# Scores and attend with products of 64 rows and 32 columns, and PSUM split by pairs of token blocks

## The edit

Each product of scores and attend is split into two. The rows of the array are halved: partitions 0 to 63 hold blocks `a` = 0, 1 and partitions 64 to 127 blocks `a` = 2, 3, and since the tiles are block-diagonal each half needs only its own 32 of the 64 columns. The two halves (`g`) write different banks, so PSUM is now split by `g`, the pair of blocks, in place of `b` (scores) and `u` (attend). The number of products doubles to 128 for each phase. The first product of a scores phase for each `b`, and of each `u` of each half of attend, still takes all 128 rows. Every bank is complete only when the whole phase is, so both softmax shifts wait for the whole of the scores, and both attention transposes for the whole of attend. The layouts that the softmax and the transposes read follow.

```diff
--- before.py
+++ after.py
@@ -114,7 +114,7 @@
         key_k = sb("key_k", NB, NA, HP, NR, PAIRS)
         val = sb("val", NU, HP, NR, PAIRS)
         val_k = sb("val_k", NA, NU, HP, NR, PAIRS)
-        row_max = sb("row_max", NB, NQ * NA)
+        row_max = sb("row_max", 2, NQ * NA // 2 * NB)
         probs = sb("probs", NQ, NA, NB, H)
         row_sum = sb("row_sum", NQ, NA, NB)
         row_inv = sb("row_inv", NQ, NA, NB)
@@ -128,10 +128,12 @@
         x1T_by_u = x1T[:, :, :].rearrange("p x n -> p (x n)").rearrange("p (u b m n) -> p u b m n", u=NU, b=NB, m=KC)
         hid = sb("hid", TOK)
 
-        ps_scores = pb("ps_scores", NB, NQ, NA, H)
+        ps_scores = pb("ps_scores", 2, N)
+        score_at = ps_scores[:, :, :].rearrange("p g (q a b j) -> p g q a b j", q=NQ, a=2, b=NB)
         ps_proj = pb("ps_proj", NB, NU * F)
         ps_adapter = pb("ps_adapter", NT, N)
         ps_att = pb("ps_att", 2, N)
+        att_at = ps_att[:, :, :].rearrange("p g n -> p (g n)").rearrange("p (a u q d) -> p a u q d", a=NA, u=NU, q=NQ)
         ps_up = [ps[:, :, 0:TOK].rearrange("p b (m n) -> p b m n", m=KC) for ps in (ps_adapter, ps_proj)]
 
         style_in_sb = sem("style_in_sb")
@@ -272,6 +274,10 @@
         @block.tensor
         def _(pe):
 
+            def row_half(first, g):
+
+                return slice(0, P) if first else slice(g * 64, (g + 1) * 64)
+
             def styles(ko):
 
                 pe.wait_ge(style_in_sb, 16)
@@ -340,14 +346,17 @@
                         pe.wait_ge(dve_key_q_ready, b + 1)
                     if e >= 1:
 
-                        pe.wait_ge(probsT_ready, after(e + -1, 2, b + 1))
+                        pe.wait_ge(probsT_ready, after(e + -1, 2, 2))
                     for q in range(NQ):
                         for c in range(NC_):
-                            r = c * NQ + q
-                            last = nc.tensor.matmul(
-                                ps_scores[c * SLOTS:(c + 1) * SLOTS, b, q].rearrange("p a j -> p (a j)"),
-                                key_q[:, b, r].rearrange("p u h -> p (u h)"),
-                                key_k[:, b, :, :, r].rearrange("p a x l -> p (a x) l"), start=True, stop=True)
+                            for g in range(2):
+                                r = c * NQ + q
+                                part = row_half(q == 0 and c == 0 and g == 0, g)
+                                last = nc.tensor.matmul(
+                                    score_at[c * SLOTS:(c + 1) * SLOTS, g, q, :, b],
+                                    key_q[part, b, r].rearrange("p u h -> p (u h)"),
+                                    key_k[part, b, 2 * g:2 * g + 2, :, r].rearrange("p a x l -> p (a x) l"),
+                                    start=True, stop=True)
                     last.then_inc(scores_mm, 1)
 
             def transpose_probs(e):
@@ -356,7 +365,7 @@
                 for half in range(2):
                     for i in range(QH):
                         last = nc.tensor.transpose(
-                            ps_scores[:, half].rearrange("p q a h -> p (q a h)")[:, i * P:(i + 1) * P],
+                            ps_scores[:, half, i * P:(i + 1) * P],
                             probs[:, half * QH + i].rearrange("p a b j -> p (a b j)"), ident[:, :])
                     last.then_inc(probsT_mm, 1)
 
@@ -371,10 +380,13 @@
                     for u in range(NU):
                         for q in range(half * QH, (half + 1) * QH):
                             for c in range(NC_):
-                                last = nc.tensor.matmul(
-                                    ps_att[c * SLOTS:(c + 1) * SLOTS, u, q * KEYS:(q + 1) * KEYS],
-                                    probsT[:, q, c, u].rearrange("p b h -> p (b h)"),
-                                    val_k[:, :, u, :, c * NQ + q], start=True, stop=True)
+                                for g in range(2):
+                                    part = row_half(u == 0 and q == half * QH and c == 0 and g == 0, g)
+                                    last = nc.tensor.matmul(
+                                        att_at[c * SLOTS:(c + 1) * SLOTS, 2 * g:2 * g + 2, u, q],
+                                        probsT[part, q, c, u].rearrange("p b h -> p (b h)"),
+                                        val_k[part, 2 * g:2 * g + 2, u, :, c * NQ + q],
+                                        start=True, stop=True)
                         if half == 1:
                             last.then_inc(att_mm, 1)
 
@@ -426,7 +438,7 @@
                 pe.wait_ge(adapter_ready, after(e, 1, 1))
                 for k in range(KC):
                     for b in range(NB):
-                        last = nc.tensor.matmul(ps_scores[b * HID:(b + 1) * HID, u].rearrange("p q a h -> p (q a h)")[:, 0:P],
+                        last = nc.tensor.matmul(ps_scores[b * HID:(b + 1) * HID, u, 0:P],
                                                 w_down[:, k, :], x1T_by_u[:, u, b, k, :],
                                                 start=(k == 0), stop=(k == KC - 1))
                 last.then_inc(down_mm, 1)
@@ -554,7 +566,7 @@
 
             def exponentials(e, b):
                 act.wait_ge(shifted, after(e, 2, b + 1))
-                part = probs[:, :, :, b, :].rearrange("p q a j -> p (q a) j")
+                part = probs[:, :, 2 * b:2 * b + 2].rearrange("p q a b j -> p q (a b j)")
                 nc.scalar.activation(part, part, ACT.Exp, scale=D ** -0.5).then_inc(exps_ready, 1)
 
             def place_probs(e, half):
@@ -565,7 +577,7 @@
                 for b in range(NB):
                     last = nc.scalar.activation(
                         probsT[:, half * QH:(half + 1) * QH, :, :, b, :].rearrange("p q c u h -> p (q c u) h"),
-                        ps_scores[:, half].rearrange("p q a h -> p (q a) h"), ACT.Copy, scale=bit_mask[:, b:b + 1])
+                        ps_scores[:, half].rearrange("p (r h) -> p r h", h=H), ACT.Copy, scale=bit_mask[:, b:b + 1])
                 last.then_inc(probsT_ready, 1)
 
             def output_weights(e):
@@ -618,7 +630,7 @@
             def last_hidden(e, u):
 
                 act.wait_ge(down_mm, after(e, 1, u + 1))
-                nc.scalar.activation(hid[:, u * P:(u + 1) * P], ps_scores[:, u].rearrange("p q a h -> p (q a h)")[:, 0:P],
+                nc.scalar.activation(hid[:, u * P:(u + 1) * P], ps_scores[:, u, 0:P],
                                      ACT.Relu).then_inc(hid_ready, 1)
 
             squares(0)
@@ -792,16 +804,18 @@
                     nc.vector.transpose(val[:, u].rearrange("p x r l -> p x l r"),
                                         ps_proj[:, :, u * F:(u + 1) * F].rearrange("p b (j d) -> p d b j", d=D)).then_inc(val_ready, 1)
 
-            def softmax_shift(e, b):
-
-                dve.wait_ge(scores_mm, after(e, 2, b + 1))
-                score = ps_scores[:, b].rearrange("p q a j -> p (q a) j")
-                nc.vector.tensor_reduce(row_max[:, b], score, AX.X, ALU.max).then_inc(max_ready, 1)
-                dve.wait_ge(max_ready, after(e, 2, b + 1))
+            def softmax_shift(e, g):
+
+                dve.wait_ge(scores_mm, after(e, 2, 2))
+                score = ps_scores[:, g].rearrange("p (r j) -> p r j", j=H)
+                nc.vector.tensor_reduce(row_max[:, g], score, AX.X, ALU.max).then_inc(max_ready, 1)
+                dve.wait_ge(max_ready, after(e, 2, g + 1))
                 if e >= 1:
                     dve.wait_ge(probsT_mm, after(e - 1, 2, 2))
-                nc.vector.tensor_tensor(probs[:, :, :, b, :].rearrange("p q a j -> p (q a) j"), score,
-                                        row_max[:, b].unsqueeze(2).to_broadcast([P, NQ * NA, H]),
+                nc.vector.tensor_tensor(probs[:, :, 2 * g:2 * g + 2].rearrange("p q a b j -> p q (a b) j"),
+                                        score.rearrange("p (q r) j -> p q r j", q=NQ),
+                                        row_max[:, g].rearrange("p (q r) -> p q r", q=NQ).unsqueeze(3).to_broadcast(
+                                            [P, NQ, 2 * NB, H]),
                                         ALU.subtract).then_inc(shifted, 1)
 
             def row_sums(e):
@@ -820,9 +834,9 @@
 
             def attention_tokens(e, u):
 
-                dve.wait_ge(att_mm, after(e, 2, u + 1))
+                dve.wait_ge(att_mm, after(e, 2, 2))
                 nc.vector.transpose(att[:, :, u].rearrange("p b d h -> p d b h"),
-                                    ps_att[:, u, :].rearrange("p (q a d) -> p d a q", q=NQ, a=NA)).then_inc(att_ready, 1)
+                                    att_at[:, :, u].rearrange("p a q d -> p d a q")).then_inc(att_ready, 1)
 
             def normalise(e):
```

## The computation

```python
def modulated_linear(x, s, aff_w, aff_b, w, b):
    style = s @ aff_w.T + aff_b
    w_mod = w[None, :, :] * style[:, None, :]
    demod = jax.lax.rsqrt(jnp.sum(w_mod * w_mod, axis=2) + EPS)
    w_mod = w_mod * demod[:, :, None]
    return jnp.einsum('bni,boi->bno', x, w_mod) + b

# layer 0: F = 256, 16 heads of D = 16; each token attends over its own heads
kx = modulated_linear(x, s, k_aff_w, k_aff_b, k_w, k_b).reshape(B, N, H, D)
scores = jnp.einsum('bnhd,bnjd->bnhj', kx, kx) / math.sqrt(D)
A = jax.nn.softmax(scores, axis=-1)
out = jnp.einsum('bnhj,bnjd->bnhd', A, kx).reshape(B, N, F)
x = x + modulated_linear(out, s, o_aff_w, o_aff_b, o_w, o_b)

# layer 1: an adapter with 64 hidden values
w_down = down_project[None] * (c @ down_gamma)[:, None, :] + (c @ down_beta)[:, None, :]
act = jax.nn.relu(jnp.einsum('bsd,bdh->bsh', x, w_down))
w_up = up_project[None] * (c @ up_gamma)[:, None, :] + (c @ up_beta)[:, None, :]
x = x + (jnp.einsum('bsh,bhd->bsd', act, w_up) + x)
```

## The kernel as it stood

| | |
|---|---|
| time, median of 3 | 155.98 us (155.74 to 157.97) |
| the profiled execution | 155.67 us, its span 153.7 us |
| TensorE products busy | 138.4 us (90%), 2562 instructions |
| TensorE weight loads busy | 100.8 us (66%) |
| VectorE busy | 118.6 us (77%) |
| ScalarE busy | 107.2 us (70%) |
| GpSimd busy | 59.4 us (39%) |
| scores (L347) | 1024 products, busy 17.2 us |
| attend (L374) | 1024 products, busy 16.7 us |
| chain that ended last | PE 82%, of which L374 10% and L347 9% |
| granted clock | 0.999 |

### Its profile

One profiled execution on the slowest core, in us unless ns is written; L12 is line 12 of the kernel. 1 busy time (PEld: TensorE's weight loads), 2 busy tenths in 40 slices (PEclk: granted clock), 3 DMA queues, 4 the chain that ended last, 5 costly groups with the idle time before them and its releaser, 6 DMA issues.

```text
span 153.7 us, 5990 instructions
## 1 busy us (share of the span) xinstructions
PE 138.4 (90%) x2562; PEld 100.8 (66%) x2562; DVE 118.6 (77%) x187; ACT 107.2 (70%) x182; POOL 59.4 (39%) x71
## 2 busy tenths in 40 slices
PE   6899975876998999999999999999999999996960
PEld 3598653764486847774787578757875787564840
DVE  0040998989488979798979897999799977798541
ACT  3167337993697878886988698869986998563110
POOL 8910340550064830583058305830573057304200
PEclk9999999999999999999999999999999999999999
DMA  4920044203840774079306820682068102910304
GB/s 119 294 100 0 0 141 104 73 9 87 254 145 4 210 214 109 0 201 245 83 0 194 252 83 2 192 255 82 2 191 245 61 2 52 262 48 0 136 0 136
DMA packets 8525, 17.64 MB, mean 115 GB/s; under 512 B 1208, under 2 KB 3128, under 8 KB 8512
## 3 DMA queue, kind: packets, MB, share of 16 engines
q1 hardware_dynamic: 8080, 16.42, 38.0%
q10 hardware_dynamic: 432, 1.05, 1.7%
HBM read 9.05 MB, written 4.22 MB: 86 GB/s over the span
## 4 chain that ended last, share of the span: by engine, by line
PE 82%; DVE 8%; issue 4%; ACT 2%; DVEq 0%; POOL 0%; POOLq 0%; ACTq 0%
PE ps_proj L328 18%; PE ps_att L397 17%; PE ps_att L374 10%; PE ps_scores L347 9%; PE ps_att L389 5%; PE ps_scores L358 5%; PE ps_adapter L452 5%; PE ps_adapter L463 4%; PE ps_proj L286 2%; PE ps_att L419 2%; PE ps_adapter L296 2%; DVE key_k L784 2%; DVE keyT L765 1%; DVE att L824 1%; DVE att_n L867 1%
## 5 line engine op out<-in xcount | busy, mean ns | idle before, releaser
L705 POOL TENSOR_TENSOR key_q<-keyT,bit_mask 128x512 f32<-128x512 f32 x30 | 32.1, 1089 | 62.2 <-DVE keyT L765 62.2
L597 ACT ACTIVATE key_k<-keyT 32x512 f32<-32x512 f32 x58 | 36.5, 629 | 5.6 <-DVE keyT L765 5.1
L328 PE MATMUL ps_proj<-w_k,xT 128*128 128x256 f32 x128 | 33.3, 406 | 2.0 <-ACT ps_proj L552 2.0
L328 PEld LDWEIGHTS ps_proj<-w_k,xT 128*128 128x128 f32 x128 | 24.6, 203 | 5.6 <-issue 2.1
L397 PE MATMUL ps_att<-attT,w_o 128*128 128x512 f32 x56 | 25.8, 604 | 1.5 <-ACT attT L605 0.7
L566 ACT ACTIVATE probsT<-ps_scores,bit_mask 128x512 f32<-128x512 f32 x32 | 19.3, 681 | 1.6 <-PE ps_scores L358 1.5
L347 PE MATMUL ps_scores<-key_k,key_q 128*32 128x64 f32 x1024 | 17.2, 219 | 2.1 <-issue 1.0
L347 PEld LDWEIGHTS ps_scores<-key_k,key_q 128*32 128x32 f32 x1024 | 15.5, 108 | 4.8 <-issue 3.4
L397 PEld LDWEIGHTS ps_att<-attT,w_o 128*128 128x128 f32 x56 | 10.1, 189 | 12.7 <-issue 10.2
L374 PEld LDWEIGHTS ps_att<-val_k,probsT 128*32 128x32 f32 x1024 | 15.1, 108 | 3.4 <-issue 3.0
L374 PE MATMUL ps_att<-val_k,probsT 128*32 128x64 f32 x1024 | 16.7, 219 | 0.4 <-issue 0.4
(11 more groups left out here) (77 smaller groups left out, 190.4 us busy)
## 6 DMA issues: line engine op xcount, KB each, us to landing
xT<-in_x SPq DMA_DIRECT2D x8, 512.0 KB, 3.3
val_k<-val SPq DMA_DIRECT2D x32, 128.0 KB, 2.4
out<-out_sb SPq DMA_DIRECT2D x16, 256.0 KB, 2.8
row_bc<-batch_rows SPq DMA_DIRECT2D x8, 320.0 KB, 4.6
key_row_bc<-batch_rows SPq DMA_DIRECT2D x6, 128.0 KB, 4.4
adapter_sb<-in_adapter ACTq DMA_DIRECT2D x1, 513.0 KB, 7.8
wT<-in_wT ACTq DMA_DIRECT2D x2, 256.0 KB, 4.9
style_sb<-in_style SPq DMA_DIRECT2D x1, 262.0 KB, 4.0
```

Of the source, the lines that this page charges most:

```text
L328: last = nc.tensor.matmul(ps_proj[:, b, u * F:(u + 1) * F], xT[:, k, t * P:(t + 1) * P], w_k[:, k, :], start=False, stop=(k == KC - 1), sk ...
L597: last = nc.scalar.activation(key_k[part, b, a], keyT[part, b], ACT.Copy)
L705: last = nc.gpsimd.tensor_tensor(key_q[:, b, :, u, :].rearrange("p r (x l) -> p x r l", l=PAIRS), keyT[:, b], bit_mask[:, u:u + 1].unsquee ...
```

## Measured

The edit cost 20.8% of the run time.

The kernel takes 190.57 us (187.88 to 193.06, 4 runs) against 155.86 us: the ratio is 1.2075 with a 95% interval of 1.2003 to 1.2148. The profiled execution took 187.88 us, its span is 186.1 us. Its runs fall in two groups, about 188 and 193 us; the ratio is taken from the lower group alone.

A forecast was written before the change was run, and what follows sets the result against it. TensorE was taken to bound the loop at 15.47 us an element, with VectorE nearly as full. To 156.0 us came 3.5 of lost overlap (8 x 0.4 = 3.2, some 0.3 for the first softmax): 159.5 us, between 155.5 and 165.5.

The forecast's parts named there:

- the lost overlap: Attention transposes start 0.4 us later per element, both banks ready only at attend's end: 3.2 us, plus 0.3 for first softmax.
- 256 pairs would take 2.0 us: Attend and scores: at 7 ns a pair 1.8 us, plus 0.2 for the last product; almost nothing gained on TensorE.
- a little loss: TensorE: going from the full-height first product to half height costs a little; no size given.
- a stall for the longer instruction stream: TensorE: this, or issue slower than 7 ns, leads to the top of the range, 165.5 us.
- the softmax shifts in the loop lose nothing by their wait: Loop: shifts start at 69.84 behind VectorE's own finish, after the scores' end at 69.78, so no loss.
- The rival on the other side: Attend and scores: pairs issue at 4 ns, each phase about 1.2 us, near 151.5 us; faster by over 2% given 0.12.

## Review

### Why the prediction was wrong

I predicted 159.5 us, 155.5 to 165.5, and measured were 190.57 us. The main cause: the change doubles the number of TensorE's instructions in scores and attend, and TensorE is then held up by the rate at which load and product pairs start (about half of the loss) and by the fetching of new code with the low clock seen beside it (about the other half), in place of the columns that it streams. With the doubled products kept and the halved rows undone, the kernel took 188.39 us, 1.2078 of the kernel before against 1.2075 with the whole change. The direction was right, but in good part by luck: the lost overlap, which was to bring it, brings about 2.5 of some 32 us. Two of the steps failed, and the clock was left out.

**Step that failed: 256 pairs would take 2.0 us.** I took 7 ns a pair from the first four products of attend, on free tiles, and a start is no measure of the run: in the kernel after, 28 pairs begin in 0.15 us early in attend and then 1 in the next 0.10 us. In the best stretch of the phase a pair takes 8.3 ns (72 pairs in 0.60 us), later 9.3 ns, and each full-height product among those of half height adds about 0.3 us (two more of them took attend from 2.86 to 3.46 us), where I had only "a little loss". So attend is 2.86 us, 0.8 us more than before. The scores are 3.13 us, 1.1 us more; a part of that is in none of these terms and stays open. With the lost overlap, a pass of the loop takes 17.43 us for 15.41. Five passes lose 10.1 us where my sum had 0.4 for each, 2.0; at this rate, about 1 us a phase, all sixteen phases lose some 16 of the 32 us. Before the change a pair takes 13.9 ns for twice the columns; two pairs at 8.3 ns take 16.6 ns in its place, so that nothing is left of what the halving was to gain. What holds the pairs at 8.3 ns, or at 9.6 ns with all 128 rows, isn't shown. The Trainium skill (TensorEngine Tiling (Array Packing), Key Properties) says that a change of tiling mode drains the engine; the 0.3 us measured in attend, and 0.2 us in the scores, agree.

**Step that failed: new code was given no price.** I named a stall for the longer instruction stream only as the way to the top of the range. With the low clock it is about half of the loss. Up to the end of the first pass of the loop, where all of TensorE's code is new, the kernel loses 18.6 of its 32.4 us; the five phases of scores and attend in that stretch would lose only about 1 us each at the rate of the later passes. The five further passes, with the code in place, lose 10.1. The first pass alone takes 8.6 us more: 3.6 are holes (4.06 us for 0.42 before), 2.9 are the output projection at the low clock, and about 2 are what every later pass loses. In new code TensorE stops after 128 pairs or after about 250, in the first pass of the loop for 0.58, 1.98 and 1.50 us. With the loop written out, so that every pass is new code, the changed kernel took 228.78 us; its code-loading queue moved 36 packets for 14, and the passes took 24.2 us in the mean for 17.43. A packet is 0.59 MB over 36, 16 KB. A stop ends 2.2 to 3.0 us after such a packet begins. In the first pass before the change, TensorE still had 2.0 us of work when the packet began and stopped for 0.42 us; with the change it had 1.9, 0.5 and 0.9 us. The written-out loop cost the kernel before only 4% (ratio 1.0415). The Trainium skill (Runtime: NRT & Kernel Launch, Instruction fetch mechanics) says that an engine's code is fetched in blocks of 16 KiB, 256 instructions, and calls the cost of crossing a block "mostly hidden". The block size agrees with these runs. The cost isn't hidden here, at up to 1.98 us a block, and 2.61 us with the loop written out; the measurement decides.

**Missed with it: the clock.** I had the clock at its upper level throughout, as in the profile before. In the kernel after it is at 1.2 GHz from 23.6 to 30.4 and from 37.3 to 54.2 us, and the untouched output projection takes 6.60 us for 3.70. The mean granted clock is 0.862 with the loop written out and 0.905 to 0.921 with the change, in four executions. But the kernel before had anything from 0.949 to 1.000 in its executions, at nearly the same time (155.59 us with 0.950, 155.68 with 0.999), so the mean alone says little of the cost. With the phases ahead of the loop put back the clock still fell once before any changed phase, so that how much of the low clock the holes bring isn't settled. That run also shows that the parts don't simply add: putting back three of sixteen phases took 10.2 us off the time to the first output projection, and 7.9 us off the span, as the clock was then low later on, in the loop.

**Step that held: the overlap.** That both transposes and both softmax shifts wait for whole phases was put at 3.5 us. The kernel before with these late waits alone took 158.01 us, ratio 1.0158 (1.0078 to 1.0239), about 2.5 us, and 0.26 us more in each pass where I had 0.4. That the softmax shifts in the loop lose nothing by their wait held there as well. With the whole change VectorE does wait 0.62 us before them, but for scores that end later. All this is a small part of 32 us.

**The rival on the other side** was that pairs issue at 4 ns with eight tiles, for 151.5 us. No sustained rate came near it: the fastest was 8.3 ns a pair, and the fastest burst 28 pairs in 0.15 us, 5.4 ns each.

### What to carry to other kernels

Splitting small products into more and smaller ones gains only as long as the array's columns, and not the instructions, are the limit: judge by the time of a pair in the middle of a phase, never at its start. Count TensorE's instructions as a cost of code too: in code that runs once the engine stops when its instructions run out before the next 16 KB are there, here 2.2 to 3.0 us after their packet begins, while this kernel's loop paid it once, in its first pass. The sign in the profile is issue time before a group in the first pass that is missing from later passes, with packets of the code-loading queue beside it.

### What the runs showed of the hardware

- Load and product pairs on free tiles start 7 ns apart at first (three within 0.02 us), and 8.3 to 9.3 ns apart in the run of attend with eight tiles of 64 rows; with 128 rows and 32 columns they are 9.6 ns apart, so halving rows doesn't raise the rate by much. The Trainium skill (TensorE: Matmul & The Clock Gate, Wait — 56ns, not 53.3ns?) puts the smallest distance between starts at about 25 ns however small a product is; across different tiles the distance measured here, 8.3 ns, is a third of that, and the measurement decides.
- A product of full height between products of half height costs about 0.3 us in attend and 0.2 us in the scores.
- New code of TensorE comes in packets of 16 KB on queue q8, and each hole inside a stage ends 2.2 to 3.0 us after such a packet begins, in the kernels before and after and with the loop written out.
- TensorE's loop of 568 pairs was fetched in its first pass and ran without such a hole in the five behind it: from 75 to 165 us no packet of q8 is seen. Written out, the same work took 40.8 us more in the span.
- ScalarE, VectorE and GpSimd took the new layouts at the cost of the old: VectorE 118.5 for 118.6 us, ScalarE 107.5 for 107.2 us.
